# Two four-unit 64x64 products of a triangular block inverse: each issued over two array quarters instead of one, in a gated delta-rule layer on one core

## The chip, the cores and the metric

One Trainium2 chip, one of its cores. The metric is the device time of one execution in microseconds (us). The kernel before the change took 2399.23 us, the median of three runs (2399.05 to 2401.52).

## What is computed

One layer: a gated delta-rule attention with 16 key heads, 32 value heads and a head width of 128, over 2 batches of 1024 tokens, with a residual and a layer norm, and behind it a small linear layer with another residual and norm. Cut to what matters:

```
def step(state, inp):                      # the reference walks token by token
    q_t, k_t, v_t, g_t, b_t = inp
    state = state * exp(g_t)
    kv_mem = einsum('bhkv,bhk->bhv', state, k_t)
    delta = (v_t - kv_mem) * b_t
    state = state + k_t * delta
    out = einsum('bhkv,bhk->bhv', state, q_t)
```

The kernel computes it in chunks of 128 tokens. Inside a chunk the dependence of one token on the earlier ones is a triangular 128x128 system per unit, I + L, with L strictly triangular. Its inverse is formed explicitly and multiplied with the right side.

## The kernel before

**Work.** A unit is one value head of one batch. An item is one key head and one chunk, with U = 4 units (2 batches, 2 value heads). There are 16 key heads of 8 chunks: 128 items, in 128 steady slots after 3 slots of preparation. A slot t works on three items at once: projections, convolution and decay products of item t + 3, the lower levels of the inverse of item t + 1 and t + 2, and the end of the inverse, the output and the new state of item t. All is float32. Each matmul shows in the trace as two passes, with a weight load before each.

**The inverse.** GpSimd (POOL) solves the 16x16 diagonal blocks of item t + 2 (lines 1003 to 1029). Its results go through DRAM: SyncE (SP) copies the matrix rows out when VectorE has written them (`m_rows`, line 278), copies POOL's result out (`from_lanes`, line 285), loads the next diagonals (`lanes`, line 290), waits for `from_lanes` to land, issues eight small transfers into `tu` (line 298), and then eight transfers of zeros into `mp` (line 305). TensorE (PE) doubles the blocks: `quarters` (lines 385 to 392) runs four 64x64 products of each unit, one in each quarter of the 128x128 array (rows 0 to 63 or 64 to 127 of the operands, columns to output partitions 0 to 63 or 64 to 127). Lines 423 to 428 form the two 64x64 diagonal inverses and a transposed top one, three quarters for each unit. The last step is the off-diagonal 64x64 block, -X2 (M X1) for each unit, in two single products:

- Line 437: `wx = M X1`. Operands on partitions 0 to 63, the results of all four units in `ps[6][64:128]`, columns 64u. ScalarE (ACT) copies them with a factor of -1 into `wx[64:128]` (line 638, the helper is line 612), and counts `a_w`.
- Line 454: operands on partitions 64 to 127, the results in `ps[6][0:64]`, columns 256 + 64u. ACT copies them into `uf[0:64, :, 64:128]` (line 650, helper line 612), and counts `a_xo`.

**The order on PE** is written out by hand. After line 437 come the projections `project(9, 2, ...)` and `project(10, 3, ...)` (lines 445 and 447, helper line 372), then line 454, then four more projection matmuls (line 464). Line 475 is the product of the whole inverse with its right side, the y product (helper line 366, `bank<-dl,uf`). It waits for `a_xo`, for `d_dl`, and at line 472 for `blocks_out`, the landing of the `tu` transfers which SP issued in the same slot. Those are read by `quarters` right behind the y product. ACT copies y to `ys` (line 659, helper line 612), and PE multiplies it with the attention matrix (line 487) and with the keys for the state (line 496). Then come the output projection (line 536), the key products (line 507) and the next level of the inverse.

**The way back.** From y the work goes by ACT (`ys`, `vch`, three copies `nn`, then the squares of lines 678 and 684), to VectorE (`var`, `wk`, `kd`, `acc`, and the four `mp` operations of line 895), and each slot's `mp` is what SP waits for ahead of `m_rows`.

**The order on ACT** around the change: three copies of lines 628 to 630, four `vt` (line 636), the copy to `wx`, the two first taps `cv` (line 607), four `os` (line 646), the copy to `uf` (line 650), the tanh of `kq` (line 653), the tanh of `zs` (line 657), `ys`.

Of the kernel before, what the change touches and what calls it, by code (L numbers as in the profile page):

```python
# [8 lines left out]
ACT = mybir.ActivationFunctionType  # L9

P = 128
# [3 lines left out]
NV = 2  # L15
U = NB * NV
# [13 lines left out]
HB = P // 2  # L30
# [15 lines left out]
def build(nc, xwin, xtok, wall, wab, dtb, alog, normw, wout, fw, fscale, fbias, const, out):  # L46
    ctx = ExitStack()
    with ctx:
        def sb(name, shape, dt=F32):
            return ctx.enter_context(nc.sbuf_tensor(name, shape, dt))  # L50

        def sem(name):
            return ctx.enter_context(nc.semaphore(name))
# [18 lines left out]
        mp = sb("mp", [P, RING, U, 2, P])  # L72
# [3 lines left out]
        uf = sb("uf", [P, U, 3 * HB])  # L76
# [29 lines left out]
        wx = sb("wx", [P, U, HB])  # L106
# [19 lines left out]
        ps = [ctx.enter_context(nc.psum_tensor(f"bank{i}", [P, 512], F32)) for i in range(8)]  # L126

        def bank(g, a=None, b=None):
            v = ps[g % 8][:]
            if a is None:  # L130
                return v
            return v[:, 0:a * b].rearrange("p (a b) -> p a b", a=a)
# [11 lines left out]
        a_tap, a_thz, a_thkq, a_thv, a_n, a_x1, a_xt, a_xl, a_w, a_xo, a_o1, a_y, a_ss, a_sso, a_dec, a_vt, a_on = (  # L144
            sem("act_" + n) for n in "tap thz thkq thv n x1 xt xl w xo o1 y ss sso dec vt on".split())
# [10 lines left out]
        def wait(eng, s, value):  # L156

            if isinstance(value, int) and value <= 0:
                return
            eng.wait_ge(s, value)  # L160
# [11 lines left out]
        def with_state(loop, r):  # L172

            return loop[0] * (NC - 1) + loop[1] * RING + r
# [10 lines left out]
        def unless_first(eng, loop, r, do):  # L185

            if r == 0:
                only(eng, loop[1] > 0, do)
            else:
                do()  # L190
# [136 lines left out]
        def _(pe):  # L327
# [3 lines left out]
            for cb in range(NC * NB):  # L331
# [5 lines left out]
                for k in range(KT):  # L337
                    last = nc.tensor.matmul(
                        ps[cb // 8][:, (cb % 8) * 64:(cb % 8 + 1) * 64], xw[:, c, k, b, TAPS - 1:WIN],
                        wabs[:, k, :], start=k == 0, stop=k == KT - 1)  # L340
# [6 lines left out]
            for c in range(ITEMS * U // P):  # L347
                last = nc.tensor.matmul(ps[6][:, c * P:(c + 1) * P], flat(ghi)[:, c * P:(c + 1) * P], le, start=True, stop=True)
# [6 lines left out]
            def body(t, r, cx, loop):  # L355
                steady = not isinstance(t, int)
                m1, m2, m3 = t + AHEAD, t + 1, t
                r1, r2, r3 = (r + AHEAD) % RING, (r + 1) % RING, r
# [17 lines left out]
                def times_state(g, n, done):  # L376
                    for b in range(NB):
                        last = nc.tensor.matmul(bank(g, NB, 2 * P)[:, b], kq[:, r3, b, n, :],  # L378
                                                state[:, b].rearrange("p v d -> p (v d)"), start=True, stop=True)
                    last.then_inc(done, 1)  # L380


                halves = (slice(0, HB), slice(HB, P))
# [33 lines left out]
                if do3:  # L417

                    pe.wait_ge(in_x, 16)
                    pe.wait_ge(d_vn, m3 + 1)  # L420
                    pe.wait_ge(d_acc, m3 + 1)
                    top = halves[0]
                    for u in range(U):
                        for h in halves:
                            nc.tensor.matmul(ps[1][h, HB * u:HB * (u + 1)], vn[h, 1, u], vn[h, 0, u], start=True, stop=True)  # L425
                        last = nc.tensor.matmul(ps[6][HB:P, HB * (U + u):HB * (U + u + 1)], vn[top, 0, u], vn[top, 1, u],  # L426
                                                start=True, stop=True)
                    last.then_inc(p_x, 1)

                    unless_first(pe, loop, r, lambda: times_state(5, 0, p_ks))  # L430

                    to_channels(m3)

                    pe.wait_ge(in_x, 16)
                    pe.wait_ge(a_x1, m3 + 1)
                    for u in range(U):
                        last = nc.tensor.matmul(ps[6][HB:P, HB * u:HB * (u + 1)], mp[0:HB, r3, u, 0, HB:P], uf[0:HB, u, P:P + HB],  # L437
                                                start=True, stop=True)
                    last.then_inc(p_w, 1)

                    pe.wait_ge(a_xt, m3 + 1)
                    pe.wait_ge(a_xl, m3 + 1)
                else:
                    wait(pe, d_kd, m1)
# [3 lines left out]
                if do3:  # L448

                    pe.wait_ge(in_x, 16)  # L450
                    pe.wait_ge(a_w, m3 + 1)
                    pe.wait_ge(a_xl, m3 + 1)
                    for u in range(U):
                        last = nc.tensor.matmul(ps[6][0:HB, HB * (U + u):HB * (U + u + 1)], wx[HB:P, u], uf[HB:P, u, HB:P],  # L454
                                                start=True, stop=True)
                    last.then_inc(p_xo, 1)

                if not do3:
# [3 lines left out]
                for v in range(NV):  # L462
                    for k in range(KT):
                        last = nc.tensor.matmul(zb[:, v], w[:, 4 + v, k, :], xw[:, cx, k, :, TAPS - 1:WIN],  # L464
                                                start=k == 0, stop=k == KT - 1)
# [25 lines left out]
                for n in range(2 * NB):  # L491
                    last = nc.tensor.transpose(bank(17, 4, P)[:, n], kq[:, r1, n % NB, n // NB, :], ident)  # L492
# [13 lines left out]
                for b in range(NB):  # L506
                    last = nc.tensor.matmul(bank(20, NB, 2 * P)[:, b], kq[:, r1, b, 0, :],  # L507
                                            kq[:, r1, b].rearrange("p n i -> p (n i)"), start=True, stop=True)
# [11 lines left out]
                for u in range(U):  # L520
                    last = nc.tensor.transpose(bank(19, U, P)[:, u], vch[:, u // NV, u % NV, :], ident)  # L521
                last.then_inc(p_vt, 1)

            def to_channels(m):

                pe.wait_ge(a_on, m + 1)
                for u in range(U):
                    last = nc.tensor.transpose(bank(8, U, P)[:, u], os_[:, u], ident)  # L528
                last.then_inc(p_ot, 1)
# [9 lines left out]

            pe.wait_ge(in_wo, 16)  # L540
            slots(pe, body)

            to_channels(ITEMS)
# [5 lines left out]
            for k in range(KT):  # L549
                for o in range(KT):  # L550
                    last = nc.tensor.transpose(bank(4, 4, P)[:, KT * k + o], wfo[:, o, k * P:(k + 1) * P], ident)
# [12 lines left out]
            for c in range(NC):  # L564
# [5 lines left out]
                for b in range(NB):  # L570
                    for k in range(KT):
                        last = nc.tensor.matmul(bank(2 + c % 2, NB, HID)[:, b], yt[c % 2][:, KT * b + k], wfi[:, k],
                                                start=k == 0, stop=k == KT - 1)
# [4 lines left out]
        def _(act):  # L578
# [17 lines left out]
            def body(t, r, cx, loop):  # L596
                steady = not isinstance(t, int)
                m1, mb, m2, m3 = t + AHEAD, t + 2, t + 1, t
                r1, rb, r3 = (r + AHEAD) % RING, (r + 2) % RING, r
# [3 lines left out]
                def tap0(n, dst, g, s, before):  # L603

                    act.wait_ge(s, m1 + 1)
                    wait(act, before, m1)
                    nc.scalar.activation(dst, bank(g, NB, WIN)[:, :, 0:P], ACT.Copy,  # L607
                                         scale=taps[:, TAPS * n:TAPS * n + 1]).then_inc(a_tap, 1)

                def copy(dst, src, s, done, m, scale=1.0):  # L610
                    act.wait_ge(s, m + 1)
                    nc.scalar.activation(dst, src, ACT.Copy, scale=scale).then_inc(done, 1)  # L612

                def part(g, h, n, to):
                    return ps[g % 8][h, HB * U * n:HB * U * to]

                by_unit = lambda ap: ap.rearrange("p (u c) -> p u c", u=U)
                top, low = slice(0, HB), slice(HB, P)
# [16 lines left out]
                    for u in range(U):  # L635
                        nc.scalar.activation(vt[:, rb, u], bank(19, U, P)[:, u], ACT.Copy, scale=nk[:, u:u + 1]).then_inc(a_vt, 1)
                if do3:
                    copy(wx[low], by_unit(part(6, low, 0, 1)), p_w, a_w, m3, -1.0)
                tap0(2, cv[:, :, 0, :], 9, p_v0, d_v)
                tap0(3, cv[:, :, 1, :], 10, p_v1, d_v)  # L640
                if do3:
                    def q_scaled():
                        act.wait_ge(p_ot, m3 + 1)
                        act.wait_ge(p_qs, with_state(loop, r))
                        for u in range(U):
                            nc.scalar.activation(os_[:, u], bank(7, U, P)[:, u], ACT.Copy,
                                                 scale=si[:, r3, 2, u:u + 1]).then_inc(a_o1, 1)

                    unless_first(act, loop, r, q_scaled)
                    copy(uf[top, :, HB:P], by_unit(part(6, top, 1, 2)), p_xo, a_xo, m3)  # L650
                act.wait_ge(d_cvk, m1 + 1)
                act.wait_ge(d_cvq, m1 + 1)
                nc.scalar.activation(kq[:, r1], ckq[:], ACT.Tanh, scale=0.5).then_inc(a_thkq, 1)
# [15 lines left out]
                if do2:  # L669
# [4 lines left out]
                                         scale=-1.0).then_inc(a_n, 1)  # L674
# [16 lines left out]
                if do3:  # L691
                    act.wait_ge(g_rstd, m3 + 1)
                    for u in range(U):
                        last = nc.scalar.activation(os_[:, u], os_[:, u], ACT.Copy, scale=rstd[:, u:u + 1])  # L694
                    last.then_inc(a_on, 1)

            slots(act, body)

            act.wait_ge(f_wt, 1)
# [410 lines left out]
```

## Time and profile before

| | |
|---|---|
| median of three runs | 2399.23 us |
| the profiled execution | 2400.91 us |
| its span, first to last instruction | 2399.1 us |
| mean granted TensorE clock | 0.993 of 2.4 GHz |
| PE busy with matmuls | 2310.5 us, 96% of the span |
| VectorE, ACT, POOL busy | 86%, 75%, 71% |

PE is TensorE's matmuls, PEld its weight loads, DVE is VectorE, SPq the queue of DMA issues of SyncE. A group of instructions is shown with its line, engine, operation, what is written and read, the shape, the count, and times. A line is often that of a helper, so the tile names tell calls apart: line 366 with `dl,uf` is the y product. In a timeline the first number is the start and the second the time from the first start to the last end of the merged instructions. Busy time overlaps: a matmul's record includes its latency, and the next one starts before it has ended.

### The profile page before, as it was taken

The page shows a single profiled execution, that of the slowest core. Times are in us where ns is not written, and L with a number is a line of the kernel's source. Part 1 is how long each engine was busy: PE and PEld are TensorE (multiplying, and loading weights), DVE is VectorE, ACT ScalarE, POOL GpSimd, SP SyncE. Part 2 cuts the span into 40 slices and gives each one's busy share as a digit, 9 for nine tenths or more (in the row PEclk, how much of TensorE's full clock was granted, in tenths as well). Part 3 has the DMA queues.
Part 4 walks back from the last instruction along what each step waited for, and adds up shares of the span by engine and source line. Part 5 has one row for each costly group of instructions (what it writes and reads, how often), then busy time and mean ns, then how long its engine had stood idle before and what let it go on. Part 6 is the DMA issues. An engine that isn't in the chain of part 4 may idle for free.

```text
span 2399.1 us, 79610 instructions
## 1 busy us (share of the span) xinstructions
PE 2310.5 (96%) x23662; PEld 1921.4 (80%) x23662; DVE 2057.0 (86%) x5358; ACT 1792.2 (75%) x6170; POOL 1697.1 (71%) x4565
## 2 busy tenths in 40 slices
PE   5899999999999999999999999999999999999996
PEld 4687888878888787888878888888888888888885
DVE  5688888888888888888888888888888888888888
ACT  3577777777777777777777777777777777777772
POOL 1677777777777777777777777777777777777774
PEclk9899999999999999999999999999999999999998
DMA  3221221222112222122222222221212222222121
GB/s 142 46 58 38 45 56 42 59 42 54 43 42 57 44 54 47 39 53 48 52 48 51 43 45 50 50 51 45 56 37 48 53 45 56 42 54 43 41 59 38
DMA packets 406908, 120.91 MB, mean 50 GB/s; under 512 B 307096, under 2 KB 384744, under 8 KB 406632
## 3 DMA queue, kind: packets, MB, share of 16 engines
q1 hardware_dynamic: 402280, 103.76, 19.5%
q10 hardware_dynamic: 4608, 16.91, 2.2%
q8 instruction: 9, 0.15, 0.0%
q14 instruction: 11, 0.09, 0.0%
HBM read 71.35 MB, written 44.90 MB: 48 GB/s over the span
## 4 chain that ended last, share of the span: by engine, by line
PE 82%; ACT 5%; DMA 3%; DVE 3%; SPq 3%; issue 3%; POOL 1%; DVEq 0%; POOLq 0%; ACTq 0%
PE bank L372 17%; PE bank L366 15%; PE bank L378 9%; PE bank L464 9%; PE bank L536 8%; PE bank L507 4%; ACT ys L612 3%; PE bank L391 3%; PE bank L437 3%; PE bank L454 3%; PE bank L521 3%; PE bank L425 3%; PE bank L492 2%; SPq L298 2%; PE bank L528 2%
## 5 line engine op out<-in xcount | busy, mean ns | idle before, releaser
L1025 POOL TENSOR_TENSOR tl<-tl,prod 32x14 f32<-32x14 f32 (+6 forms) x1820 | 524.5, 288 | 142.6
L1021 POOL TENSOR_TENSOR prod<-lanes,tl 32x14 f32<-32x14 f32 (+6 forms) x1820 | 503.8, 277 | 132.5
L372 PE MATMUL bank<-xw,wh 128*128 (+1 forms) x2096 | 521.9, 391 | 18.6 <-issue 10.2
L372 PEld LDWEIGHTS bank<-xw,wh 128*128 128x128 f32 x2096 | 385.7, 190 | 89.7 <-issue 20.0
L799 DVE SCALAR_TENSOR_TENSOR cv<-bank,wh,cv 128x256 f32<-128x256 f32 x786 | 355.9, 480 | 96.6 <-ACT cv L607 90.0
L799 DVE SCALAR_TENSOR_TENSOR ckq<-bank,wh,ckq 128x256 f32<-128x256 f32 x786 | 344.1, 479 | 20.9 <-ACT ckq L607 5.2
L1008 POOL TENSOR_TENSOR tl<-lanes,cst 32x256 f32<-32x256 f32 x130 | 109.2, 840 | 273.5 <-DMA lanes<-m_rows 273.5
L607 ACT ACTIVATE ckq<-bank,wh 128x256 f32<-128x256 f32 x262 | 124.3, 474 | 236.3 <-PE bank L372 236.3
L464 PE MATMUL bank<-xw,wh 128*128 (+1 forms) x1048 | 260.9, 390 | 0.0
L536 PE MATMUL bank<-wo,og 128*128 128x256 f32 x1032 | 245.8, 381 | 7.9 <-DVE os L852 7.0
L378 PE MATMUL bank<-state,kq 128*128 128x256 f32 x896 | 243.4, 394 | 0.0
L895 DVE SCALAR_TENSOR_TENSOR mp<-bank,bp,dec 128x256 f32<-128x256 f32 x524 | 216.5, 475 | 0.0
L612 ACT ACTIVATE uf<-bank 64x256 f32<-64x256 f32 x512 | 194.1, 379 | 29.3 <-PE bank L426 20.8
L536 PEld LDWEIGHTS bank<-wo,og 128*128 128x128 f32 x1032 | 186.1, 190 | 31.9 <-DVE os L852 10.8
L464 PEld LDWEIGHTS bank<-xw,wh 128*128 128x128 f32 x1048 | 187.0, 188 | 30.7
L607 ACT ACTIVATE cv<-bank,wh 128x256 f32<-128x256 f32 x262 | 124.2, 474 | 99.1 <-PE bank L372 96.8
L993 POOL TENSOR_TENSOR gm<-gr,cst 128x512 f32<-128x512 f32 x131 | 166.6, 1271 | 43.0 <-DMA gr<-g_rows 37.5
L694 ACT ACTIVATE os<-os,rstd 128x128 f32<-128x128 f32 x512 | 163.7, 390 | 37.6 <-POOL rstd L1018 37.6
L858 DVE SCALAR_TENSOR_TENSOR state<-state,si,bank 128x128 f32<-128x128 f32 x448 | 125.7, 342 | 61.8 <-PE bank L366 61.8
L378 PEld LDWEIGHTS bank<-state,kq 128*128 128x128 f32 x896 | 152.2, 190 | 20.5
L690 ACT ACTIVATE dec<-gm,si 128x128 f32<-128x128 f32 x524 | 167.0, 399 | 0.0
L1018 POOL TENSOR_TENSOR rstd<-var,mhalf 128x4 f32<-128x4 f32 x128 | 130.5, 1019 | 38.6 <-DVE var L881 37.3
(137 smaller groups left out, 5493.9 us busy)
## 6 DMA issues: line engine op xcount, KB each, us to landing
gr<-g_rows SPq DMA_DIRECT2D x132, 256.0 KB, 3.2
m_rows<-mp SPq DMA_DIRECT2D x130, 256.0 KB
mp<-cst SPq DMA_DIRECT2D x1040, 4.0 KB, 1.8
tu<-from_lanes SPq DMA_DIRECT2D x1032, 8.0 KB, 1.7
wh<-wall ACTq DMA_DIRECT2D x16, 776.0 KB, 4.4
from_lanes<-tl SPq DMA_DIRECT2D x258, 32.0 KB
lanes<-m_rows SPq DMA_DIRECT2D x130, 32.0 KB, 1.9
wo<-wout ACTq DMA_DIRECT2D x16, 256.0 KB, 2.7
```

The costliest lines, as they stand in the source:

```text
L366: last = nc.tensor.matmul(bank(g, U, P)[:, u], left(u), right(u), start=True, stop=True)
L372: last = nc.tensor.matmul(bank(g, NB, WIN), w[:, n, k, :], xw[:, cx, k, :, :], start=k == 0, stop=k == KT - 1)
L378: last = nc.tensor.matmul(bank(g, NB, 2 * P)[:, b], kq[:, r3, b, n, :], state[:, b].rearrange("p v d -> p (v d)"), start=True, stop=True)
L464: last = nc.tensor.matmul(zb[:, v], w[:, 4 + v, k, :], xw[:, cx, k, :, TAPS - 1:WIN], start=k == 0, stop=k == KT - 1)
L536: last = nc.tensor.matmul(bank(22, NB, HID)[:, b], og[:, NV * b + v], wo[:, v, :], start=v == 0, stop=v == NV - 1)
L607: nc.scalar.activation(dst, bank(g, NB, WIN)[:, :, 0:P], ACT.Copy, scale=taps[:, TAPS * n:TAPS * n + 1]).then_inc(a_tap, 1)
L612: nc.scalar.activation(dst, src, ACT.Copy, scale=scale).then_inc(done, 1)
L690: nc.scalar.activation(dec[:, u], gm[:, u], ACT.Exp, bias=si[:, r1, 0, u:u + 1]).then_inc(a_dec, 1)
L799: nc.vector.scalar_tensor_tensor(dst, bank(g, NB, WIN)[:, :, i:i + P], taps[:, TAPS * n + i:TAPS * n + i + 1], dst, ALU.mult, ALU.add).the ...
L895: nc.vector.scalar_tensor_tensor(mp[:, r1, u], bank(20, 4, P)[:, 2 * (u // NV):2 * (u // NV) + 2], bp[:, u:u + 1], bc(dec[:, u], 1, 2), AL ...
L1021: nc.gpsimd.tensor_tensor(part, bc(lanes[:, j, j + 1:], 2, j), bc(tl[:, 0, j, 0:j], 1, n), ALU.mult).then_inc(g_step, 1)
L1025: nc.gpsimd.tensor_tensor(tl[:, 0, j + 1:, 0:j], tl[:, 0, j + 1:, 0:j], part, ALU.subtract).then_inc(g_step, 1)
```

## The change

Line 437's four units are issued as two pairs: units 0 and 2, then 1 and 3. Of each pair the first goes to output partitions 64 to 127 and the second to 0 to 63, both in the same columns of `ps[6]`. Line 454's units are issued likewise, with the first of the pair to partitions 0 to 63 and the second to 64 to 127. The operands, the weight loads and the number of matmuls are the same. As the results now lie in two partition halves, each of the two ACT copies of 64x256 becomes two copies of 64x128, one of which moves its half to the other partitions. The semaphores are counted once, with the last of each.

```
-                    for u in range(U):
-                        last = nc.tensor.matmul(ps[6][HB:P, HB * u:HB * (u + 1)], mp[0:HB, r3, u, 0, HB:P], uf[0:HB, u, P:P + HB],
-                                                start=True, stop=True)
+                    for n in range(NV):
+                        for u, o in ((n, halves[1]), (NV + n, halves[0])):
+                            last = nc.tensor.matmul(ps[6][o, HB * n:HB * (n + 1)], mp[0:HB, r3, u, 0, HB:P], uf[0:HB, u, P:P + HB],
+                                                    start=True, stop=True)
                     last.then_inc(p_w, 1)
...
-                    for u in range(U):
-                        last = nc.tensor.matmul(ps[6][0:HB, HB * (U + u):HB * (U + u + 1)], wx[HB:P, u], uf[HB:P, u, HB:P],
-                                                start=True, stop=True)
+                    for n in range(NV):
+                        for u, o in ((n, halves[0]), (NV + n, halves[1])):
+                            last = nc.tensor.matmul(ps[6][o, HB * (U + n):HB * (U + n + 1)], wx[HB:P, u], uf[HB:P, u, HB:P],
+                                                    start=True, stop=True)
                     last.then_inc(p_xo, 1)
...
-                    copy(wx[low], by_unit(part(6, low, 0, 1)), p_w, a_w, m3, -1.0)
+                    act.wait_ge(p_w, m3 + 1)
+                    for n, h in enumerate((low, top)):
+                        last = nc.scalar.activation(wx[low, NV * n:NV * (n + 1)], by_unit(ps[6][h, 0:NV * HB]), ACT.Copy, scale=-1.0)
+                    last.then_inc(a_w, 1)
...
-                    copy(uf[top, :, HB:P], by_unit(part(6, top, 1, 2)), p_xo, a_xo, m3)
+                    act.wait_ge(p_xo, m3 + 1)
+                    for n, h in enumerate((top, low)):
+                        last = nc.scalar.activation(uf[top, NV * n:NV * (n + 1), HB:P], by_unit(ps[6][h, HB * U:HB * (U + NV)]), ACT.Copy)
+                    last.then_inc(a_xo, 1)
```

## Rows read from the trace of the kernel before

**Rows 1.** Page of the profile: span, and busy time by engine.

```profile
span 2399.1 us, 79610 instructions
...
PE 2310.5 (96%) x23662; PEld 1921.4 (80%) x23662; DVE 2057.0 (86%) x5358; ACT 1792.2 (75%) x6170; POOL 1697.1 (71%) x4565
```

**Rows 2.** PE in one slot: start us, us, engine line op out<-in xcount.

```profile
1206.55 0.68 PE L437 MATMUL bank<-uf,mp 64*64 64x64 f32 x8
1209.13 0.67 PE L454 MATMUL bank<-uf,wx 64*64 64x64 f32 x8
1211.56 1.05 PE L366 MATMUL bank<-dl,uf 128*128 128x128 f32 x8
```

**Rows 3.** Waits: engine, line, waited for: us in total, times, longest.

```profile
SPq L278 <- DVE mp L895: 576.7, 130, 10.0
...
SPq L285 <- POOL tl L1029: 2.9, 1, 2.9
...
PEld bank L366 <- DMA tu<-from_lanes: 15.8, 17, 2.8
```

**Rows 4.** Timeline of an inner slot, from one y product to the next.

```profile
1246.52 1.07 PEld L366 LDWEIGHTS bank<-dl,uf 128*128 128x128 f32 x8
...
1255.78 0.39 SPq L278 DMA_DIRECT2D m_rows<-mp  x1
...
1259.09 3.62 SPq L298 DMA_DIRECT2D tu<-from_lanes  x8
...
1264.25 0.19 PEld L366 LDWEIGHTS bank<-dl,uf 128*128 128x128 f32 x1
```

**Rows 5.** Chain that ended last, at the ends of two heads: start us, us, what.

```profile
1227.15 1.71 DMA tu<-from_lanes
...
1368.77 1.65 DMA tu<-from_lanes
...
1370.46 1.17 PE bank L366 x8
```

**Rows 6.** Weight loads of the y product in the first slot of two heads.

```profile
1228.91 0.97 PEld L366 LDWEIGHTS bank<-dl,uf 128*128 128x128 f32 x8 [0.83 <-DMA tu<-from_lanes]
...
1370.46 0.97 PEld L366 LDWEIGHTS bank<-dl,uf 128*128 128x128 f32 x8 [0.73 <-DMA tu<-from_lanes]
```

**Rows 7.** Groups by shape: line, engine, names, shapes xcount, busy us, mean ns, idle before.

```profile
L437 PE MATMUL bank<-uf,mp 64*64 64x64 f32 x1024 | 85.9, 224 | 0.0
...
L678 ACT ACTIVATE junk<-bank 128x128 f32<-128x128 f32 x524 | 138.0, 278 | 18.0 <-PE bank L492 3.9
...
L612 ACT ACTIVATE ys<-bank 128x512 f32<-128x512 f32 x128 | 76.5, 597 | 44.0 <-PE bank L366 44.0
...
L612 ACT ACTIVATE wx<-bank 64x256 f32<-64x256 f32 x128 | 48.6, 379 | 3.1
```

**Rows 8.** PE timeline of lines 425 and 426 in the slot of rows 2.

```profile
1204.44 0.27 PE L425 MATMUL bank<-vn 64*64 64x64 f32 x2
1204.45 0.27 PE L426 MATMUL bank<-vn 64*64 64x64 f32 x1
...
1204.91 0.22 PE L426 MATMUL bank<-vn 64*64 64x64 f32 x1
```

**Rows 9.** Weight loads of line 437, window 1206.54 to 1206.65.

```profile
1206.55 0.19 PEld L437 LDWEIGHTS bank<-uf,mp 64*64 64x64 f32 x2 [0.17 <-issue]
```

**Rows 10.** ACT timeline in the slot of rows 2.

```profile
1207.56 0.38 ACT L612 ACTIVATE wx<-bank 64x256 f32<-64x256 f32 x1
1208.35 0.47 ACT L607 ACTIVATE cv<-bank,wh 128x256 f32<-128x256 f32 x1 [0.41 <-PE bank L372]
...
1210.61 0.38 ACT L612 ACTIVATE uf<-bank 64x256 f32<-64x256 f32 x1
1210.87 0.63 ACT L653 ACTIVATE kq<-ckq 128x512 f32<-128x512 f32 x1
1211.82 0.60 ACT L657 ACTIVATE zs<-bank 128x512 f32<-128x512 f32 x1 [0.32 <-PE bank L464]
```

## The prediction

> **What bounds the kernel now.** The page comes first [rows 1]: PE is busy for 96% of the span, the next engine for 86%. That invites the reading that time taken off PE comes off the total. The second view, the PE timeline of a slot, shows what the change touches [rows 2]: line 437's eight passes take 0.68 us, line 454's 0.67 us, and both lie between the key products of one slot and the y product (line 366). The third view, the list of waits [rows 3], shows what is not PE: SP waits for VectorE's `mp` 130 times ahead of `m_rows`, once in each slot, and PE's load for y waits for the `tu` transfers 17 times. POOL held SP's next copy up only once.
>
> So I follow the loop through SP in one inner slot [rows 4]. The first weight load of y starts at 1246.52. The results run over ACT and VectorE to `mp`, and SP issues `m_rows` at 1255.78, 9.26 later. The eight `tu` issues begin at 1259.09 and take 3.62, so the last starts seven eighths of that later, 3.17, at 1262.26: 6.48 after `m_rows`. The next y load starts at 1264.25, 1.99 after that last issue. How much of this 1.99 is spare? At the end of a head the chain that ended last shows the bare case [rows 5]: the transfer issued at 1368.77 lands 1.65 later and y starts at 1370.46, 1.69 after the issue, with PE having waited 0.73 [rows 6]. One head earlier it is 1228.91 - 1227.15 = 1.76 [rows 5, 6]; I take 1.73. So the inner slot has only 0.26 us to spare at y. **PE is the bound, but a dependent loop of nearly the same length stands right behind it**: y, ACT, VectorE, SP, `from_lanes`, `tu`, y. None of the two changed products lies in that loop; both lie beside it.
>
> **The change, part by part.** *PE, line 437.* Eight passes in 0.68, of which the last one's own 0.22 is latency [rows 2, 7]: seven steps in 0.46. Two consecutive loads take 0.19 together where one is 0.13 [rows 9], so a step is 0.06 and the first one about 0.10. With pairs in two quarters there are four rounds for eight, and four steps of 0.06 go: 0.24 us. What supports that two quarters run at once is lines 425 and 426 [rows 8]: three quarters, two of which read the same operand rows 0 to 63, do 24 passes between 1204.44 and the last start at 1204.91, the same 0.46 as eight passes of line 437. *PE, line 454.* The same, 0.24. Together 0.48 a slot, over 128 slots (1024 passes of line 437 by 8 [rows 7]) 61 us, if PE alone decides.
>
> A rule of the Trainium skill speaks against this. First the row: the second load of line 437 starts 0.06 after the first [rows 9], while the first matmul, which in such a group takes 0.27 [rows 8], is still in flight on the same rows. The page "TensorE: Matmul & The Clock Gate", under "What overlaps and what doesn't" in its part on packing, says that a weight load overlaps with matmuls in flight only where its row group differs. By that rule pairs on the same rows would take turns and the 0.48 would be 0; the row contradicts it, and I take the 0.48.
>
> *ACT.* Each 64x256 copy of 379 ns becomes two of 64x128. No such shape is in the trace. From 597 ns for 512 columns and 379 for 256 [rows 7] a column costs 0.85 ns, which gives 270 ns for 128; the 128x128 read of PSUM on line 678 is 278. So a pair takes about 0.55, 0.17 more. The lower bound is no cost at all, as ACT starts the tanh of `kq` 0.26 after the `uf` copy started [rows 10]; the upper is that a small copy costs the full 379 ns, 0.38 more. I take 0.17, nearest to line 678. Who waits: behind the `wx` copy stands the first tap `cv`, ahead of which ACT idles 0.41 [rows 10]. `wx` would end at 1208.11 instead of 1207.94, and `cv` could start at 1208.35 - 0.24 = 1208.11: hidden, just. PE needs `a_w` only at line 454, 1.2 later. The `uf` copy is driven by the projections and comes 0.24 earlier, so its pair ends at 1210.99 - 0.24 + 0.17 = 1210.92; y's matmuls start at 1211.56 now [rows 2] and some 0.3 earlier by the sum below, so 0.34 is left, and 0.13 at the upper bound. The tanh of `zs` idles 0.32 ahead of it [rows 10] and covers the rest. Cost on the path: zero. If that cover is gone, `a_xo` delays y by up to 0.1 a slot. The transfers, POOL and the count of matmuls don't change.
>
> *What is late next.* When PE reaches y 0.48 earlier, `blocks_out` is not there: the wait for `tu`, now in 17 slots, comes in every slot. The gain of an inner slot is then its 0.26 to spare, less jitter, plus a small second part: a y that starts on an idle array has its eight loads done in 0.97 instead of 1.07 [rows 4, 6], so y ends 0.10 sooner, and with it all that follows in the loop. The inner loop becomes 9.26 - 0.10 + 6.48 + 1.73 = 17.37, against 1264.25 - 1246.52 = 17.73 now [rows 4]: up to 0.36. SP is a little slower in some slots, and landings vary by 0.07 [rows 5] without slack to absorb them, so I take 0.28 for each of the six inner slots of a head. The first slot takes 1246.52 - 1228.91 = 17.61 now [rows 4, 6] and gains 0.18; the last already ends in the wait and gains only the 0.10 of its own y. A head: 6 x 0.28 + 0.18 + 0.10 = 1.96, over 16 heads 31 us. Bounds: 61 if the loop gives way, 0 if the pairs take turns. I say **30 us**: 2400.9 - 30 = 2371 for an execution like the profiled one. The median of the runs shown is 1.7 below that execution, so 2369.
>
> **The rivals.** *All of PE's gain comes through.* The 9.26 from y to `m_rows` would have to shrink with PE's lead, because some of it waits for PE. For it: 96% busy [rows 1]. Against it: where PE already waits for `tu`, the head of 1228.91 to 1370.46 [rows 6] still keeps SP's step from `m_rows` to `tu`, and everything between y and `mp` starts from y. 2400.9 - 61 - 1.7 = 2338.
>
> *Two quarters on the same rows take turns*, as the rule would have it: nothing gained on PE, and ACT's 0.34 a slot hidden as before. Then it is 2399, no change. Against it: [rows 8, 9].
>
> *Slower: a restart at each change of quarter.* The place is every step inside lines 437 and 454. If alternating on the same rows costs the first step's 0.10 for each pass instead of 0.06, seven steps cost 0.28 more per product, and with both products and 128 slots that is 72 us, 2471 in all. It decides from the point where a step is over 0.066, the present mean. Lines 425 and 426 alternate between quarters without it [rows 8], but they put the two products on the same rows into different banks, and the change puts them into one. A milder form is ACT's: copies at 379 ns with pairs that take turns bring `a_xo` to 1210.99 + 0.38 = 1211.37, 0.19 ahead of y's matmul [rows 2] and so just about where its first load of 0.19 [rows 4] must start: 0.03 a slot, 2403.
>
> **How the numbers follow.** About 0.2% of the time, 5 us, is what a measurement of this kernel can tell from no change. The forecast, the loop through SP as the new bound: 0.72, with a range of its own of 2357 to 2385. All of PE's gain, or most: 0.12. Turns: 0.08. Slower: 0.06, restart and ACT together. The missing 0.02 is a gain under 5 us by jitter. So faster 0.84, same 0.10, slower 0.06. The range leaves out the last three and a small tail of the forecast, and takes in the full gain: 2336 to 2387.
>
> **What would show it.** In the changed profile the eight passes of lines 437 and 454 take about 0.44 instead of 0.68, with the pass count as now. The copies to `wx` and `uf` are 64x128, twice as many, at about 270 ns. PE's y load waits for `tu` in nearly all 128 slots, for about 0.2 each, 20 to 30 us in all. From y to `m_rows` it is some 9.16, from the last `tu` issue to y 1.7. The inner slot takes 17.4 to 17.5. I am wrong if y doesn't wait and the slot is 17.25 (the loop gave way), if the eight passes still take 0.68 (turns), or if y waits for ACT's `uf` (the copies were not hidden).

## The result, and the profile after

The changed kernel takes 2375.64 us in the median of four runs (2373.40 to 2376.43), against 2399.40 for the kernel before in the same series. The ratio is 0.9897, with a 95% interval of 0.9882 to 0.9913: 24 us faster, of the 61 that the prediction gave PE's part of the change by itself. Forecast were 2369 us, a gain of 30, in a range of 2336 to 2387. The profiled execution took 2376.43 us, 24.5 less than the one before.

The page after, which answers to [rows 1]:

```profile
span 2374.5 us, 79866 instructions
...
PE 2278.0 (96%) x23662; PEld 1854.9 (78%) x23662; DVE 2056.1 (87%) x5358; ACT 1832.1 (77%) x6426; POOL 1698.6 (72%) x4565
```

The groups by shape after. Lines 437 and 454 are now 438 and 456, the split copies lines 642 and 657; they answer to [rows 7]:

```profile
L366 PEld LDWEIGHTS bank<-dl,uf 128*128 128x128 f32 x1024 | 123.9, 191 | 62.4 <-DMA tu<-from_lanes 62.4
...
L657 ACT ACTIVATE uf<-bank 64x128 f32<-64x128 f32 x256 | 69.8, 273 | 1.5
L642 ACT ACTIVATE wx<-bank 64x128 f32<-64x128 f32 x256 | 69.4, 271 | 4.6
...
L438 PE MATMUL bank<-uf,mp 64*64 64x64 f32 x1024 | 57.4, 230 | 0.0
L456 PE MATMUL bank<-uf,wx 64*64 64x64 f32 x1024 | 57.3, 230 | 0.0
```

The matmuls are as many as before and a mean pass is about as long (230 against 224 ns), but line 438's passes keep PE busy for 57 us where line 437's took 86 [rows 7], since they overlap. A small copy takes 272 ns; worked out from the slope were 270. PE's load queue now stands idle for 62.4 us ahead of the loads of y.

The loads and passes of line 438 in one slot:

```profile
1246.02 0.31 PEld L438 LDWEIGHTS bank<-uf,mp 64*64 64x64 f32 x8 [0.17 <-issue]
1246.02 0.45 PE L438 MATMUL bank<-uf,mp 64*64 64x64 f32 x8
```

Later in the same slot, PE and ACT timelines, to be held against [rows 2] and [rows 10]:

```profile
1248.37 0.45 PE L456 MATMUL bank<-uf,wx 64*64 64x64 f32 x8
1248.75 2.00 PE L466 MATMUL bank<-xw,wh 128*128 x8
1250.72 1.13 PE L366 MATMUL bank<-dl,uf 128*128 128x128 f32 x8
```

```profile
1248.85 1.14 ACT L651 ACTIVATE os<-bank,si 128x128 f32<-128x128 f32 x4
1249.85 0.56 ACT L657 ACTIVATE uf<-bank 64x128 f32<-64x128 f32 x2
1250.31 0.62 ACT L661 ACTIVATE kq<-ckq 128x512 f32<-128x512 f32 x1
```

Eight passes take 0.45 instead of 0.67. But y's matmuls start 2.35 after line 456, where they started 1211.56 - 1209.13 = 2.43 after line 454 [rows 2], and take 1.13 instead of 1.05. So y ends 3.48 after the start of the second product, as before: the second product's whole 0.23 is gone by the end of y. The next slot, SP, PE's loads and ACT, which answers to [rows 4]:

```profile
1250.69 0.97 PEld L366 LDWEIGHTS bank<-dl,uf 128*128 128x128 f32 x8 [0.34 <-DMA tu<-from_lanes]
...
1259.83 0.40 SPq L278 DMA_DIRECT2D m_rows<-mp  x1
1263.14 3.63 SPq L298 DMA_DIRECT2D tu<-from_lanes  x8
...
1267.33 0.56 ACT L657 ACTIVATE uf<-bank 64x128 f32<-64x128 f32 x2
1268.16 0.97 PEld L366 LDWEIGHTS bank<-dl,uf 128*128 128x128 f32 x8 [0.34 <-DMA tu<-from_lanes]
```

From y to y is 17.47 instead of 17.73. y to `m_rows` is 9.14, forecast was 9.16; y starts 1.84 after the last `tu` issue, which is at 1263.14 + 3.18 = 1266.32 by the same reckoning; forecast was 1.73. And y starts 0.27 after the second `uf` copy has ended at 1267.89, with ACT's copies standing right behind its four `os`. **Two things end just ahead of y, and the profile names one of them**: `tu`. PE waits there for several semaphores in a row, so this attribution doesn't decide it. The list of waits after says the same:

```profile
PEld bank L366 <- DMA tu<-from_lanes: 62.4, 128, 2.6
```

128 times, as forecast (nearly all of the 128 slots), but for 62.4 us and not for 20 to 30: 19.4 of it stand ahead of the first y of the 16 heads, and 43.0 ahead of the other 112, 0.38 each where 0.2 was expected. Which of the two it is, or both, was for the experiments.

### The profile page after: what moved, and what is told of

Read it like the earlier page. It is cut to its first block, busy times and chain, and to the rows that moved or that the text cites. A ratio compares the mean times of both kernels' runs of the same rounds, so it can differ in the third digit from the quotient of the medians.

```text
span 2374.5 us, 79866 instructions
## 1 busy us (share of the span) xinstructions
PE 2278.0 (96%) x23662; PEld 1854.9 (78%) x23662; DVE 2056.1 (87%) x5358; ACT 1832.1 (77%) x6426; POOL 1698.6 (72%) x4565
## 4 chain that ended last, share of the span: by engine, by line
PE 76%; ACT 5%; DMA 5%; SPq 5%; DVE 4%; issue 4%; POOL 1%; DVEq 0%; POOLq 0%; ACTq 0%
PE bank L366 16%; PE bank L372 16%; PE bank L466 8%; PE bank L378 8%; PE bank L538 7%; PE bank L509 4%; SPq L298 3%; ACT ys L614 3%; PE bank L391 3%; PE bank L523 2%; PE bank L494 2%; DMA from_lanes<-tl 2%; PE bank L425 2%; DMA tu<-from_lanes 2%; PE bank L530 2%
## 5 line engine op out<-in xcount | busy, mean ns | idle before, releaser
L1033 POOL TENSOR_TENSOR tl<-tl,prod 32x14 f32<-32x14 f32 (+6 forms) x1820 | 548.0, 301 | 142.6
L1029 POOL TENSOR_TENSOR prod<-lanes,tl 32x14 f32<-32x14 f32 (+6 forms) x1820 | 483.0, 265 | 132.5
L366 PEld LDWEIGHTS bank<-dl,uf 128*128 128x128 f32 x1024 | 123.9, 191 | 62.4 <-DMA tu<-from_lanes 62.4
L614 ACT ACTIVATE uf<-bank 64x256 f32<-64x256 f32 x384 | 145.7, 380 | 27.3 <-PE bank L426 20.5
```

The lines of the kernel that those rows point to most:

```text
L366: last = nc.tensor.matmul(bank(g, U, P)[:, u], left(u), right(u), start=True, stop=True)
L1029: nc.gpsimd.tensor_tensor(part, bc(lanes[:, j, j + 1:], 2, j), bc(tl[:, 0, j, 0:j], 1, n), ALU.mult).then_inc(g_step, 1)
L1033: nc.gpsimd.tensor_tensor(tl[:, 0, j + 1:, 0:j], tl[:, 0, j + 1:, 0:j], part, ALU.subtract).then_inc(g_step, 1)
```

## The experiments

The theory on record was the loop: the missing half of PE's gain is spent in y waiting for `tu`. Each kernel below is compared with the kernel before of its own series.

**The wait for `tu` behind y.** Only `quarters` reads `tu`, so the wait can stand ahead of it, after y.

```
                     pe.wait_ge(a_vt, U * m1)
-                    pe.wait_ge(blocks_out, 16 * NBLK * (m2 + 1))
                     pe.wait_ge(zeroed, 16 * NBLK * (m2 + 1))
                     ...
                     pe.wait_ge(in_x, 16)
+                    pe.wait_ge(blocks_out, 16 * NBLK * (m2 + 1))
                     if not steady:
-                        pe.wait_ge(blocks_out, 16 * NBLK * (m2 + 1))
                         pe.wait_ge(zeroed, 16 * NBLK * (m2 + 1))
```

> The changed kernel, with PE's wait for the tu transfers (blocks_out) moved from ahead of the y product to behind it, ahead of quarters, which alone reads tu. Loop theory (the y product waiting for tu took the other half of PE's gain): y no longer waits, the inner slot falls from 17.5 to about 17.25 us, and the rest of the 61 us comes: 2338 to 2345 us. Rival (the missing half went into the split copies on ACT or into PE itself, and the wait is only where idle time collects): the wait moves to quarters or elsewhere, 2370 to 2380 us.

> The kernel before, with the same wait moved behind the y product. Loop theory: only the 16 head ends waited for tu, about 0.5 us each, so 2389 to 2396 us. A rival by which the wait's place costs PE something in every slot (a stall of the weight load ahead of y) would give more, 2370 to 2385 us.

Measured: 2355.66 us for the changed kernel with the wait moved (ratio 0.9814, 0.9801 to 0.9827), 2385.72 for the kernel before with it (0.9942, 0.9928 to 0.9955). Neither expectation for the changed one holds: it gained 20 on the changed kernel, where the loop theory wanted 31 to 38 and its rival next to nothing. The kernel before came out 3 us below the 2389 to 2396 of the loop theory. Two inner slots of the changed kernel with the wait moved (loads of y, and ACT's copies ahead of them; the row of 1274.83 has only the first two of eight loads, as its window ends there):

```profile
1256.43 0.56 ACT L656 ACTIVATE uf<-bank 64x128 f32<-64x128 f32 x2
1257.26 0.97 PEld L366 LDWEIGHTS bank<-dl,uf 128*128 128x128 f32 x8 [0.34 <-issue]
...
1273.99 0.56 ACT L656 ACTIVATE uf<-bank 64x128 f32<-64x128 f32 x2
1274.83 0.30 PEld L366 LDWEIGHTS bank<-dl,uf 128*128 128x128 f32 x2 [0.34 <-issue]
...
1292.30 0.97 PEld L366 LDWEIGHTS bank<-dl,uf 128*128 128x128 f32 x8 [0.34 <-issue]
```

The slots are still 17.57 and 17.47 long, the idle time ahead of y is still 0.34, and y still starts 0.27 and 0.28 after the copies' end at 1256.99 and 1274.55. Without `tu` the inner slots are as long as with it. The gain came elsewhere, for both kernels: at the head ends, where the slot is now 16.4 instead of 17.5 us long (16.8 instead of 17.6 in the kernel before) and the next one up to 0.1 longer, and 3 us of it ahead of the first y. So the theory that `tu` alone holds the inner slots is wrong.

**One product at a time.** The diff is the change's, cut to line 437 with its copy, or to line 454 with its copy.

> Line 437's product and its copy as in the changed kernel, line 454's and its copy as before. PE gains 0.24 us a slot, just under the room that the loop leaves. Loop theory: nearly the whole effect of the change, 2375 to 2382 us. Rival (the two parts add, each with half of the effect): 2387 us, 2385 to 2390.

> Line 454's product and its copy as in the changed kernel, line 437's and its copy as before. Loop theory: as for the first alone, 2375 to 2382 us. Rival (the parts add): 2387 us. If the second's split copy delays y, this one is slower than the first alone by 5 us or more.

Measured: 2380.80 us for the first alone (0.9916, 0.9903 to 0.9930), 2399.00 for the second alone (0.9994, 0.9985 to 1.0003). The first gives 19 us, and in its trace y's load starts 0.04 to 0.05 after the last landing of `tu` in every slot, and inside a head 0.5 after the end of the copy in the mean: there `tu` is the limit. **The second gives nothing**, which neither theory had; the third case of the expectation, that its split copy delays y, is the nearest. Its slot, PE, and ACT's `uf` copies:

```profile
1263.51 0.45 PE L455 MATMUL bank<-uf,wx 64*64 64x64 f32 x8
1263.89 1.99 PE L465 MATMUL bank<-xw,wh 128*128 x8
1265.85 1.13 PE L366 MATMUL bank<-dl,uf 128*128 128x128 f32 x8
```

```profile
1263.99 1.13 ACT L647 ACTIVATE os<-bank,si 128x128 f32<-128x128 f32 x4
1264.99 0.55 ACT L653 ACTIVATE uf<-bank 64x128 f32<-64x128 f32 x2
...
1265.82 0.97 PEld L366 LDWEIGHTS bank<-dl,uf 128*128 128x128 f32 x8 [0.34 <-DMA tu<-from_lanes]
```

The product is done at 1263.96, and its copy starts at 1264.99: ACT first works off four `os`, whose start is set by the tap `cv` and so by the projection ahead of line 454. A faster second product moves nothing on ACT, and the split copy ends later than the single one would. y loads 0.28 after it, and ends 3.47 after line 455's start, as in the kernel before. New theory: in the inner slots y waits for `a_xo`.

**The order on PE, and the copies alone.** By half, the units 0 and 1 go to one quarter and then 2 and 3 to the other, in place of turns. In the second kernel the products are as before, and only the two copies are split.

```
-                    for n in range(NV):
-                        for u, o in ((n, halves[1]), (NV + n, halves[0])):
+                    for o, us in ((halves[1], (0, 1)), (halves[0], (2, 3))):
+                        for u in us:
+                            n = u % NV
```

```
-                    copy(uf[top, :, HB:P], by_unit(part(6, top, 1, 2)), p_xo, a_xo, m3)
+                    act.wait_ge(p_xo, m3 + 1)
+                    for n in range(2):
+                        last = nc.scalar.activation(uf[top, NV * n:NV * (n + 1), HB:P], by_unit(ps[6][top, HB * (U + NV * n):HB * (U + NV * (n + 1))]), ACT.Copy)
+                    last.then_inc(a_xo, 1)
```

> The changed kernel with the units issued by half: units 0 and 1 to the first quarter, then 2 and 3 to the second, instead of in turn. Copies and results as in the changed kernel. If PE starts matmuls strictly in the order issued, only the passage from one quarter to the other overlaps: eight passes in about 0.62 instead of 0.45 us, PE gains 0.06 a product and 0.12 a slot, 2383 to 2392 us. If PE picks passes across the group, as in the changed kernel: 2375 us.

> Both products as in the kernel before, but each of the two 64x256 copies on ACT split into two of 64x128. Loop theory: ACT's 0.17 a copy is hidden, 2397 to 2404 us. Rival (the missing half of the gain went into ACT): 20 to 40 us slower, 2420 to 2440 us.

Measured: 2378.97 us by half (0.9909, 0.9894 to 0.9924), and 2400.40 for the copies alone (1.0001, 0.9992 to 1.0010). By half, the kernel lies between the two expectations, 4 us from each. The timeline of PE decides: it has the eight passes in the same time as in turns, where the strict order would give 0.62:

```profile
1196.61 0.45 PE L439 MATMUL bank<-uf,mp 64*64 64x64 f32 x8
```

So it isn't the written order that makes the pairs. What sorts them, PE or something ahead of it, isn't shown. The split copies by themselves cost nothing, as expected, which fits a y whose matmuls wait for the array as long as PE isn't faster.

**The loop a step longer.** One more transfer ahead of the eight `tu` issues, into a tile that nothing reads.

```
                     wait(sp, d_acc, read_m)
+                    sp.dma_start(spare[:], from_lanes[0].rearrange("h u a b -> a (h u) b")).then_inc(spare_in, 16)
```

> The changed kernel with a ninth transfer from from_lanes, into a tile that nothing reads, ahead of the eight tu issues in each slot: the loop grows by one SP issue, about 0.47 us. Loop theory: all of it shows, 128 x 0.47 = 60 us, 2430 to 2440 us. Rival (PE is the bound): 2376 to 2385 us.

> The kernel before with the same ninth transfer. Loop theory: the loop of 17.5 and 0.47 is over PE's 17.7, so the kernel before becomes bound by it too, and the change is worth next to nothing: 2430 to 2442 us, within 5 us of the changed kernel with the ninth transfer. Rival (PE is the bound and the change takes 24 us off it): 24 us or more above the changed kernel with the ninth transfer.

Measured: 2428.95 us for the changed kernel (1.0121, 1.0106 to 1.0137), 2428.94 for the kernel before (1.0120, 1.0105 to 1.0135). Both lie 1 us under their expected ranges and within 5 us of each other, as the loop theory wanted. With the loop 0.47 longer the change is worth nothing at all. For the changed kernel it cost 53 us of the 60, so it had about (60 - 53) / 128 = 0.05 us a slot left at `tu`: that limit is real too, and close by. For the kernel before it cost 29 of the 60, so that one had (60 - 29) / 128 = 0.24 left, close to the 0.26 to spare of the prediction.

**ACT's order, alone and with the moved wait.** The copies to `uf` move ahead of `os`.

```
                 if do3:
+                    act.wait_ge(p_xo, m3 + 1)
+                    for n, h in enumerate((top, low)):
+                        last = nc.scalar.activation(uf[top, NV * n:NV * (n + 1), HB:P], by_unit(ps[6][h, HB * U:HB * (U + NV)]), ACT.Copy)
+                    last.then_inc(a_xo, 1)
                     def q_scaled():
                     ...
                     unless_first(act, loop, r, q_scaled)
-                    act.wait_ge(p_xo, m3 + 1)
-                    ...
```

> The changed kernel with ACT's two uf copies moved ahead of the four os copies of line 646, so that a_xo is counted 1 us earlier. New theory (in the inner slots y waits for a_xo, whose copies stand behind os on ACT; the tu transfers are the next limit, 0.1 us behind): y starts 1.73 instead of 1.84 after the last tu issue, the inner slot is 17.37 to 17.40 instead of 17.48, 2361 to 2368 us. Old theory (tu alone binds y in every slot): no change, 2373 to 2378 us.

> The changed kernel with both: the uf copies ahead of os, and PE's wait for tu behind the y product. New theory: neither limit is left ahead of y, so all of PE's 0.46 a slot shows, and the head ends' 14 to 17 us as well: inner slot 17.25 to 17.30 us, 2322 to 2335 us. If a third loop stands right behind: 2340 to 2355 us.

> Line 454's product alone as in the changed kernel, which gave nothing (2399 us), with the uf copies ahead of os. New theory: it now gives what the first alone gives, 2374 to 2382 us. If the second's gain is lost elsewhere: 2395 to 2400 us.

> The kernel before with the same two moves. In it y's matmuls start when the array is free, so the order on ACT gives nothing in the inner slots: 2383 to 2388 us, as with the moved wait alone. The change is then worth 55 to 61 us between this kernel and the changed one with both moves.

Measured:

| kernel | us | ratio to the kernel before (95%) |
|---|---|---|
| changed, `uf` first | 2378.76 | 0.9912 (0.9898 to 0.9925) |
| changed, `uf` first, wait moved | 2332.06 | 0.9718 (0.9704 to 0.9731) |
| second product alone, `uf` first | 2379.83 | 0.9916 (0.9903 to 0.9930) |
| before, `uf` first, wait moved | 2386.28 | 0.9941 (0.9928 to 0.9955) |

The last three are inside what was expected. The order alone gives the changed kernel nothing, against the new theory's 2361 to 2368; it lies 1 us above the old theory's 2373 to 2378. Its slot says why (SP, ACT and PE's loads of the changed kernel with `uf` first):

```profile
1264.91 3.62 SPq L298 DMA_DIRECT2D tu<-from_lanes  x8
1268.09 0.56 ACT L649 ACTIVATE uf<-bank 64x128 f32<-64x128 f32 x2
...
1269.99 0.97 PEld L366 LDWEIGHTS bank<-dl,uf 128*128 128x128 f32 x8 [0.42 <-DMA tu<-from_lanes]
```

The copies now end at 1268.65, 1.34 ahead of y, and y waits on: it starts 1.91 after the last `tu` issue at 1268.08. `tu` is a limit of its own at the same height as `a_xo`. With both out of the way (the loads of y in two successive inner slots of that kernel):

```profile
1262.25 1.07 PEld L366 LDWEIGHTS bank<-dl,uf 128*128 128x128 f32 x8
...
1279.52 1.07 PEld L366 LDWEIGHTS bank<-dl,uf 128*128 128x128 f32 x8
```

no idle time stands ahead of y, the loads take 1.07 again as in the kernel before, and the slot is 17.27, which is 17.73 - 2 x 0.23. **PE's gain is all there, once both are gone.** Between the two kernels with both moves the change is worth 2386.28 - 2332.06 = 54 us, close to the 55 to 61 expected. And the second product alone, worth nothing with the old order on ACT, is worth about 20 us with the new one. (The new order alone on the kernel before was not run; on top of the moved wait it gave that kernel nothing, 2386.28 against 2385.72.) The version with both moves beats the changed kernel by 43.6 us.

The slots above are single ones. Over all inner slots of the traces (six in each of the 15 heads behind the first) the mean length is:

| kernel | mean inner slot, us |
|---|---|
| before | 17.74 |
| changed | 17.52 |
| changed, wait moved (`a_xo` left) | 17.50 |
| changed, `uf` first (`tu` left) | 17.53 |
| changed, both moves | 17.29 |

**How the changed kernel's own wait splits** can be read from its trace. Of its 112 y products inside heads, 53 start their loads 0.27 or 0.28 after the end of the `uf` copies, the shortest time that any of these kernels shows; 43 others start 0.04 after the last landing of `tu`, and 16 fit neither quite. So the two take turns at nearly the same height, and the profile's list put all of them down to `tu`. In the slot at 1250.69, which it calls a wait for `tu`, the last transfer had landed at 1250.46, and PE's wait for `a_xo` (line 473) ended at 1250.45, 0.04 after the copies.

## Why the prediction was right, and where it was not

**PE's part held.** 0.67 became 0.45, two of them 0.45 to 0.46 a slot against 0.48; quarters on the same rows and in the same bank run at once, and the rivals of turns and of a restart fall. All eight loads of line 438, on one group of rows, are over within 0.31 us, and the first matmul, 0.27 long in such a group, is in flight for most of it. The rule of the Trainium skill in "TensorE: Matmul & The Clock Gate", under "What overlaps and what doesn't", that a weight load overlaps with matmuls in flight only where its row group differs, is not what these rows show.

**That something else takes over ahead of y held**, and nearly its size: the inner slot was to be 17.4 to 17.5 and is 17.47 in the one shown and 17.52 in the mean. y waits in 128 slots. That the full gain would come through fell, as forecast: it needs two further changes.

**The landing was mis-sized.** From the last `tu` issue to y the prediction took 1.73, from two head ends [rows 5, 6]. In the kernel with `uf` first, where `tu` alone sets y, it is 1.84 in the mean and 1.65 to 2.04 from slot to slot. In the changed kernel the inner loop is 9.15 from y to `m_rows`, 6.54 to the last `tu` issue and 1.83 to y, together 17.52; the sum had 9.16, 6.48 and 1.73. So an inner slot gained 17.74 - 17.52 = 0.22 and not 0.28, the first slot of a head 0.09 and not 0.18, the last 0.04 and not 0.10: 1.45 a head for 1.96, 23 us for 31.

**The step on ACT's `uf` copies failed.** It said "so 0.34 is left", and "Cost on the path: zero". It compared the end of the copies with the start of y's matmuls, and left out that PE's next load starts 0.27 after the last copy it waits for, and the matmul 0.03 after the load: of its 0.34 only 0.04 was room. The third of the prediction's own signs of being wrong, that y waits for ACT's `uf`, came true in about half of the slots. The trace before has y's load at 1246.52 while line 464 still runs on PE's array, and y's first matmul at 1246.74, so a load could come some 0.2 later at no cost as long as the array was the limit (an estimate from these two starts). With the array free 0.23 earlier the load was late. What hid the 0.17 and the 0.27 was the very work that the change took away. The total came out near all the same, because the two limits lie within 0.1 us of each other, and either alone leaves the inner slot about as it is: 17.50 with `a_xo` alone, 17.53 with `tu` alone. That was luck in this one respect: the prediction priced one limit, and the other happened to stand at the same height. The experiment built on `tu` alone missed its expected range by 11 us.

**Left open.** That the changed kernel was 3 us faster than those with `uf` first or by half, measured in other series, was not pursued; the intervals overlap. Of the 0.27 from the copies' end to the load, the traces show 0.10 up to PE's next instruction behind the wait for `a_xo`, and 0.17 for the wait instructions queued behind that one, which PE works off only then. With `uf` first the 0.10 is the same, and the rest is over long before `tu` lands. Whether putting the wait for `a_xo` last would win back the 0.17 was not tried.

## What to carry to other kernels

A time taken off the busiest engine is worth only what the next wait ahead of its next product allows, so list every semaphore of that wait and work out each one's end, up to the first load and not to the first matmul. A profile that puts a wait for several semaphores down to one of them may name the wrong one; here it named `tu` in all 128 slots. Where two waits end together, taking away either leaves those slots as long as they were, and only both together show what is behind; don't drop a cause because its single experiment failed. And ask of each part of a change separately when its consumer can start: the second product here finished 1 us before ACT was free to copy it.

## What the runs showed of the hardware that was not expected

- Two groups of 64 output partitions on the same 64 rows, written into one bank, work at once: eight 64x64 float32 passes take 0.45 us as pairs and 0.67 in one quarter. The order in which the four units are written does not matter for it: by half and in turns it is 0.45 us.
- From the end of ACT's last `uf` copy to PE's load that waited for it 0.27 to 0.28 us passed, in three kernels alike. 0.17 of it went to wait instructions queued behind the wait that was released.
- From the issue of the last transfer into `tu` to PE's load that waited for it, 1.65 to 2.04 us passed in the kernel with `uf` first, 1.83 in the mean at the head ends and 1.84 in the other slots; at the head ends of the kernel before it was 1.77 in the mean. The load followed the landing by 0.04.
